# The values' product of an attention layer: two plain f32 calls become six calls of the rounded type

### What does this kernel compute?

```python
for l in range(6):                       # x: 8 x 1024 x 128, 4 batches of 256 tokens per core
    q = out @ Wq[l] + bq[l]; k = out @ Wk[l] + bk[l]
    v = out @ Wv[l] + bv[l]              # the product that is changed: 128 x 128 weights
    a = causal_linear_attention(phi(q), phi(k), v)      # 16 heads of 8
    h1 = layer_norm(out + a @ Wo[l] + bo[l])
    out = layer_norm(h1 + relu(h1 @ W1[l] + bf1[l]) @ W2[l] + bf2[l])
...
return x + out + quantised_product(xn)
```

### Which lines change?

The values' weights get rounded high and low parts too: the copies `heads_hi` and `heads_lo` grow from 256 to 384 columns. The values' product is made of three terms for each half of the tokens, with the high or low part of x as the stationary operand and 128 columns of weights moving; the four terms with the high part of x come first, then a wait for the low part, then the last two. The first wait is for the first copy (the rounded one) instead of both.

```diff
--- before.py
+++ after.py
@@ -131,8 +131,8 @@
 
         x_hi = sb("x_hi", [P, NB, T], F32R)
         x_lo = sb("x_lo", [P, NB, T], F32R)
-        heads_hi = sb("heads_hi", [P, 2, 2 * P], F32R)
-        heads_lo = sb("heads_lo", [P, 2, 2 * P], F32R)
+        heads_hi = sb("heads_hi", [P, 2, 3 * P], F32R)
+        heads_lo = sb("heads_lo", [P, 2, 3 * P], F32R)
         up_hi = sb("up_hi", [P, 2, FF], F32R)
         up_lo = sb("up_lo", [P, 2, FF], F32R)
 
@@ -425,15 +425,21 @@
             def values_in(f):
 
                 if f % NB == 0:
-                    pe.wait_ge(heads_loaded[f // NB], 16 * (HEADS_IN if f else 1))
+                    pe.wait_ge(s["heads_lo_ready"], f // NB + 1)
                 if f < NB:
-                    ck.wait("x0_dim", f, 2, 2)
+                    ck.wait("x0_dim", f, 2, 1)
                 else:
-                    ck.wait("xdim_stored", f - NB, 2, 2)
+                    ck.wait("xdim_stored", f - NB, 2, 1)
                 to = bank("v", f)
-                for n in range(CH):
-                    last = mm(to[:, n * P:(n + 1) * P], x_dim[:, f % NB, n * P:(n + 1) * P], weights(f, W_V),
-                              start=True, stop=True)
+                hi, lo = (t[:, f // NB % 2, 2 * P:3 * P] for t in (heads_hi, heads_lo))
+                for n in range(CH):
+                    cols = slice(n * P, (n + 1) * P)
+                    mm(to[:, cols], x_hi[:, f % NB, cols], hi, start=(n == 0), stop=False, skip_group_check=True)
+                    mm(to[:, cols], x_hi[:, f % NB, cols], lo, start=False, stop=False, skip_group_check=True)
+                ck.wait("x_lo_ready", f, 1, 1)
+                for n in range(CH):
+                    cols = slice(n * P, (n + 1) * P)
+                    last = mm(to[:, cols], x_lo[:, f % NB, cols], hi, start=False, stop=True, skip_group_check=True)
                 last.then_inc(s["v_projected"], 1)
 
             def transpose_keys(f):
@@ -645,7 +651,7 @@
 
                 act.wait_ge(heads_loaded[l], 16 * (HEADS_IN if l else 1))
                 ck.wait("projected", (l - 1) * NB - 1, 1, 1)
-                act.activation(heads_hi[:, l % 2, :], w[:, l, W_QK:W_QK + 2 * P], ACT.Copy).then_inc(s["heads_hi_ready"], 1)
+                act.activation(heads_hi[:, l % 2, :], w[:, l, W_QK:W_V + P], ACT.Copy).then_inc(s["heads_hi_ready"], 1)
 
             def split_up(l):
 
@@ -1034,7 +1040,7 @@
                 g_.tensor_tensor(lo, whole, hi, ALU.subtract).then_inc(s[done], 1)
 
             def rest_of_heads(l):
-                rest_of_weights(l, heads_hi[:, l % 2, :], heads_lo[:, l % 2, :], w[:, l, W_QK:W_QK + 2 * P], "heads_hi_ready", "heads_lo_ready")
+                rest_of_weights(l, heads_hi[:, l % 2, :], heads_lo[:, l % 2, :], w[:, l, W_QK:W_V + P], "heads_hi_ready", "heads_lo_ready")
 
             def rest_of_up(l):
                 rest_of_weights(l, up_hi[:, l % 2, :], up_lo[:, l % 2, :], w[:, l, W_1:W_1 + FF], "up_hi_ready", "up_lo_ready")
```

### Where does the old version spend its time?

The page is one execution under the profiler, slowest core; times in us unless marked ns, Lnnn a source line. Parts: engine busy times, 40 slices in busy tenths (PEclk is TensorE's granted clock), DMA queues, the critical chain, the costliest instruction groups (busy, mean ns, idle before and its releaser), DMA issues.

```text
span 338.4 us, 16752 instructions; the slowest of 8 cores (333.6 to 338.4 us)
## 1 busy us (share of the span) xinstructions
PE 307.7 (91%) x7018; PEld 254.1 (75%) x7018; DVE 248.0 (73%) x750; ACT 224.7 (66%) x546; POOL 223.1 (66%) x383
## 2 busy tenths in 40 slices
PE   2988799999998999998999999999999999999882
PEld 1856668878877878877877878877877877887672
DVE  3436868777888778888778888768688767767665
ACT  2166476777776777686787677687677687687321
POOL 5345855686696687696687696687596686674233
PEclk9869999999999999999999999999999999999978
DMA  7401211101120100111100111100110100000001
GB/s 144 143 13 29 33 29 32 32 17 23 33 34 28 33 17 26 31 38 25 30 26 17 33 31 30 33 25 18 29 35 26 34 2 5 4 2 4 19 16 31
DMA packets 11609, 10.24 MB, mean 30 GB/s; under 512 B 1296, under 2 KB 11152, under 8 KB 11536
## 3 DMA queue, kind: packets, MB, share of 16 engines
q1 hardware_dynamic: 11536, 9.19, 11.6%
HBM read 8.66 MB, written 0.52 MB: 27 GB/s over the span
## 4 chain that ended last, share of the span: by engine, by line
PE 67%; DVE 22%; issue 4%; ACT 2%; DMA 1%; POOL 1%; DVEq 0%; POOLq 0%; SPq 0%
PE G L552 10%; PE X L463 8%; PE G L417 6%; PE G L384 6%; PE G L420 5%; PE G L515 5%; PE B L479 4%; PE B L503 4%; PE G L388 3%; DVE z L762 3%; PE G L385 3%; PE B L491 3%; DVE a_dim L806 3%; DVE a_tok L802 3%; PE G L367 3%
## 5 line engine op out<-in xcount | busy, mean ns | idle before, releaser
L676 ACT ACTIVATE qm<-G,e_masked 128x256 f32<-128x256 f32 x192 | 76.7, 515 | 0.0
L682 ACT ACTIVATE relu<-G,vec 128x256 f32<-128x256 f32 x72 | 36.3, 506 | 44.4 <-PE G L388 44.4
L1018 POOL TENSOR_TENSOR vep<-mv,powers 128x2 f32<-128x2 f32 x52 | 10.1, 195 | 76.6 <-DVE mv L757 76.2
L552 PE MATMUL G<-w,relu 128*128 128x128 f32 x384 | 53.5, 283 | 0.1
L552 PEld LDWEIGHTS G<-w,relu 128*128 128x128 f32 x384 | 47.5, 194 | 2.4 <-issue 0.2
L762 DVE TENSOR_SCALAR z<-t,mv,rstd 128x128 f32<-128x128 f32 x88 | 44.5, 548 | 1.9 <-POOL rstd L1020 1.8
L1057 POOL COPY vbd<-vtok 32x256 f32<-32x256 f32 x96 | 39.8, 415 | 8.9 <-DVE vtok L834 4.5
L664 ACT ACTIVATE feat<-G,e_bias 128x256 f32<-128x256 f32 x48 | 20.2, 472 | 37.2 <-PE G L420 37.2
L1020 POOL TENSOR_TENSOR rstd<-vep,powers 128x2 f32<-128x2 f32 x52 | 36.4, 700 | 4.1
L463 PE MATMUL X<-qm,feat 64*32 64x128 f32 x1536 | 33.2, 275 | 0.9 <-issue 0.9
L417 PE MATMUL G<-lin,coef 64*128 64x256 f32 x192 | 31.7, 407 | 0.7 <-ACT lin L642 0.7
(11 more groups left out here) (112 smaller groups left out, 789.0 us busy)
## 6 DMA issues: line engine op xcount, KB each, us to landing
r<-in_rows SPq DMA_DIRECT2D x20, 112.0 KB, 3.2
w<-in_weights SPq DMA_DIRECT2D x15, 115.0 KB, 2.0
w<-in_weights SPq DMA_DIRECT2D x10, 115.5 KB, 2.1
w<-in_weights SPq DMA_DIRECT2D x10, 96.0 KB, 1.9
w<-in_weights SPq DMA_DIRECT2D x1, 576.0 KB, 8.2
xin<-in_x SPq DMA_DIRECT2D x4, 128.0 KB, 6.6
result<-x_tok SPq DMA_DIRECT2D x4, 128.0 KB, 1.8
r<-in_rows SPq DMA_DIRECT2D x1, 448.0 KB, 7.4
```

The source lines that it names most:

```text
L552: last = mm(to[:, n * P:(n + 1) * P], relu[:, k, n * P:(n + 1) * P], weights(c, W_2 + k * P), start=(k == 0 and n == 0), stop=(k == FB - 1 ...
L676: act.activation(qm[:, g, e, :], bank_of[("l0", "l1")[g], f][:, 0:T], ACT.Exp, bias=e_masked[:, e, f // NB, g:g + 1]).then_inc(s["q_masked ...
L682: act.activation(relu[:, k, :], bank_of[("h0", "h1", "h2", "h3")[k], b][:, 0:T], ACT.Relu, bias=vec[:, b // NB, V_BF1 + k:V_BF1 + k + 1]). ...
```

### What were the times without the change?

| | |
|---|---|
| time, median of 3 runs | 341.05 us (339.91 to 341.31) |
| the profiled execution's own time | 340.18 us |
| its span, slowest core | 338.4 us (cores 333.6 to 338.4) |
| mean granted clock of that core | 0.981 of full speed |
| TensorE busy | 307.7 us (91%) in 7018 matmuls |
| VectorE, ScalarE, GpSimd busy | 248.0 us (73%), 224.7 us (66%), 223.1 us (66%) |
| chain that ended last | PE 67%, DVE 22%, issue 4%, ACT 2% |
| the values' product (L435) | 96 matmul instructions, 15.3 us busy, 283 ns each |

### Faster or slower?

New time over old: 1.0105, so slower.

The kernel became slower: 344.12 us (343.80 to 344.31, 4 runs) against 340.84 us (339.91 to 341.31, 4 runs), ratio 1.0105, 95% interval 1.0078 to 1.0132. That is +3.3 us; +5.4 us had been forecast. Executions in which one die ran at a lower clock (369.92 us once with the kernel before, 376.98 us once with the six calls alone) are left out of every median and ratio.

A forecast was written before the change was run, and what follows sets the result against it. The prediction took TensorE, busy 91% of the span, to bound this stretch. 0.25 us more a unit, 6.0 us in 24 units, less some 10% lost in waits, left 5.4 us and 346.4 us, range 342.0 to 357.0 us.

The forecast's parts named there:

- a longer product delays what follows: ScalarE (all 24 units) and VectorE (15 times) wait behind the values' product on TensorE, so its lengthening passes on nearly in full.
- The cost of a call: Values' product on TensorE: six rounded calls at 0.115 us make 0.69 us, 0.25 us more a unit, 6.0 us in all.
- nine tenths reach the end: Some 10% of the 6.0 us should vanish in waits TensorE has anyway, leaving 5.4 us.
- the other parts cost little: x's low part is ready at 163.92, before its calls near 164.45; the weights' longer copies come once a layer.
- A short rounded call at the plain type's 0.22 us: Rival, values' product: six calls take 1.32 us, 0.88 us more a unit, kernel near 360 us; chance 1 in 5.
- A call at half the wide call's cost, 0.06 us: Rival, values' product: six calls take 0.36 us, 0.08 us less a unit, kernel near 339.1 us; no separate chance given.

### Why was the prediction right on the side and too high in the size?

**The main cause.** The kernel lost 3.3 us mainly because the values' product went from four matmul instructions to six, and each further one costs TensorE its weight load of 0.11 us, not its 128 columns: from the product's start to the next instruction's it went from 0.44 us to 0.62 us (medians of all cores, units behind the first layer). Four runs show it. With four, six and eight rounded calls the product took 0.39, 0.62 and 0.85 us, and a step of the last layer (from one unit's start of its attention to the next one's) 12.27, 12.49 and 12.72 us (12.30 us before the change). With half of the columns in four of the six calls it still took 0.59 us. With the same three terms in three calls of 256 columns it took 0.35 us, and the kernel ran in 339.09 us, 0.9964 (0.9948 to 0.9979) of the time before, helped by the absence of the stalls told of below. The six calls alone, without the longer copies of the weights, already took 343.6 us (ratio 1.0108, 1.0067 to 1.0149). It is not a price of every instruction, whatever it loads: in the change's trace 64 matmuls with 32 columns of weights each take 0.77 us together, 0.012 us a call:

```profile
143.68 0.77 PE L497 MATMUL B<-st,feat 64*32 64x36 f32 x64
```

The Trainium skill ("TensorE: Matmul & The Clock Gate", section "LDWEIGHTS (loading the stationary operand)") has the load's time go with the columns of the stationary operand, which gives an estimate of 107 ns for 128; the trace agrees with its 0.11 us. The Trainium skill (same page, section "Back-to-back issue gap") gives some 81 ns a matmul for 128 columns in a stream of loads and matmuls. By that figure six calls would take an estimated 0.49 us; the trace has 0.62 us, and it decides.

**That a longer product delays what follows: right.** ScalarE's wait for the transposition behind the product grew from 10.1 us to 16.2 us in total, and in the last layer, where no other engine has a hand in it, a step grew by 0.19 us.

**The cost of a call, taken as 0.115 us in all six: a little too high.** The mechanism, a weight load that 128 columns cannot hide, was the right one, but the first call starts behind one of 256 columns that hides its load, so that its successor follows after 0.06 us. The product was forecast to grow by 0.25 us a unit, 6.0 us in all; it grew by 0.18 us, and by 0.20 us with the transposition behind it, which makes 4.6 us in the 23 steps.

**That nine tenths reach the end: this is the other term that was mis-sized.** Of the 23 x 0.20 = 4.6 us, 2.0 us show in the steps with the six calls alone (their sum, mean of the cores, goes from 290.45 to 292.48 us). But the kernel before lost 1.4 us of its sum to stalls of TensorE for which the profile names no cause, and the six calls alone 0.3 us; without them the steps grew by 3.15 us, some two thirds of 4.6 us. The rest was absorbed. TensorE had been waiting in some units for VectorE, which does more work there. Before, in such a unit, ahead of the first feed-forward product:

```profile
141.92 0.35 PE L384 MATMUL G<-h_hi,up_hi 128*128 128x256 f32 x1 [0.15 <-DVE t L826]
```

and the same place after the change:

```profile
144.56 0.36 PE L384 MATMUL G<-h_hi,up_hi 128*128 128x256 f32 x1
```

The wait is gone: the unit's values' product had started 3.42 us earlier in the one (138.50) and 3.44 us earlier in the other (141.12), so nearly all of the 0.20 us was used up here. In that unit VectorE quantises a block of the input, 1.6 us of its work between the values' bias and the sum that TensorE waits for. The page before has a row of that wait (1.7 us in 5 times), but the 10% of the forecast came from no row, and a delay is absorbed in every unit that has slack, up to the slack. The stalls account for the steps that became shorter: the 14th took 13.34 us before, with a stall on seven of the eight cores, and 12.80 us after the change, with none; on the one core without a stall it took 12.66 us before.

**That the other parts cost little: half right.** The wait for x's low part ahead of the last two calls cost nothing in the unit shown, they follow at 0.11 us like the others; over the whole run seven of the eight cores show no such wait, and one shows 0.6 us of it, in the first unit. The longer copies of the weights, once a layer, were put at little and cost some 0.8 to 1.0 us: with them alone the kernel took 1.0029 (1.0004 to 1.0053) of the time before, and its steps without the stalls were 0.8 us longer. The chain of waits of the change shows where (start, us, what):

```profile
150.36 0.97 POOL heads_lo L1040
151.32 0.69 POOL res L1156
152.01 0.16 POOL vep L1024
152.17 0.07 issue
152.24 0.71 POOL rstd L1026
152.95 0.03 issue
152.98 0.04 DVE z L768
```

GpSimd's copy, 1.01 us where it had been 0.73 us, runs in line ahead of the reciprocal deviation that VectorE needs to normalise z1, and TensorE's transposition waits for z1. An engine at 66% is on the path where its queue stands between two others.

**What is luck in the total.** The 3.3 us also hold what the forecast did not have, in both directions: the copies' 0.8 us, a start that is 1.2 us longer (26.0 against 24.8 us to the first unit's attention, means of the cores), and 1.1 us fewer stalls outside the product. Longer steps of 3.8 us from calls and copies, less 1.1 us, plus 1.2 us of start make up, to 0.1 us, the 3.8 us by which the mean spans of the cores differ in the two profiled executions. That the calls' own share in the steps, some 3.2 us, and the whole loss of 3.3 us lie so close together is chance.

**The two rivals: neither happened.** A short rounded call at the plain type's 0.22 us would have made a product of 1.32 us; it was 0.62 us. A call at half the wide call's cost, 0.06 us, exists for the first call alone.

### What carries over to other kernels?

Count weight loads, not columns: in this kernel a rounded call of 256 columns costs 0.12 us and one of 128 costs 0.11 us, and so did one of the two instructions of a plain f32 call of 128. Splitting a product in high and low parts saves TensorE time only if the calls stay wide enough to cover the loads; where the output's layout allows it, make the wide side the moving one. When sizing how much of a delay reaches the end, go unit by unit through the waits of the engine that is delayed, and look at what stands behind a "small" helper operation in its own engine's order. When two traces are compared by sums of steps, take out the stalls that neither kernel's work explains: here they were 1.4 us before and 0.3 us after, against a loss of 3.3 us.

### What did the runs show of the hardware that was not expected?

The start differs from core to core by the granted clock. In the change's slowest core the clock stood at half (1.2 GHz) from 15 us to 20 us and came back between 20 us and 25 us (window, its length, busy time of PE, PEld, DVE, ACT and POOL; then granted clock, DMA share, GB/s):

```profile
15.00:20.00 5.00, 4.06 (x20) 2.90 (x17) 1.23 (x6) 1.74 (x5) 3.23 (x7) 0.50 0.01 3
20.00:25.00 5.00, 5.00 (x88) 2.69 (x94) 1.37 (x7) 3.41 (x10) 1.51 (x3) 0.67 0.01 3
25.00:30.00 5.00, 4.32 (x118) 3.51 (x104) 3.77 (x7) 1.60 (x3) 3.46 (x7) 1.00 0.17 44
```

In the kernel before, one core held 1.00 throughout these stretches and started its first `attend_states` at 22.4 us, another fell to 0.52 and started it at 26.5 us. As means of the cores these starts are 24.8 us before, 24.8 us with the copies alone, 24.9 us with four calls and 25.1 us with three wide ones, but 26.0 us in the change, 27.2 us with the six calls alone, 26.4 us with half of the columns and 26.9 us with eight. All four kernels with six or eight calls start later than all four with fewer, by one profiled execution of each, and the cores of one execution differ by 3 to 5 us. The very first product, near 9 us, takes 1.73 us in the change and 0.61 us before (means of the cores), but begins 0.6 us earlier. So about 1 us of the change's loss lies in the start; whether the longer product or chance in the clock puts it there is not settled.

The stalls in the stretches of 32 short matmuls come in the same steps in kernels with the same number of TensorE instructions. In the three traces with 7018 matmuls (before, copies alone, four calls) they lie in the 11th, 14th, 17th, 20th and 23rd step, and in no other; in the three with six calls (7066) in the 5th, and in one of them also in the 19th and 22nd; with eight calls (7114) in the 2nd, 10th and 18th; with three wide calls (6994) there is none. Their sums, as means of the cores, run from 0 to 2.0 us. What causes them no run shows.
